# Weighted sums of a graph layer: eight steps' one-hot matrices built by one comparison

**Trace summary.** The page is one execution under the profiler, slowest core; times in us unless marked ns, Lnnn a source line. Parts: engine busy times, 40 slices in busy tenths (PEclk is TensorE's granted clock), DMA queues, the critical chain, the costliest instruction groups (busy, mean ns, idle before and its releaser), DMA issues. The chain is left out here.

```text
span 6291.2 us, 70301 instructions
## 1 busy us (share of the span) xinstructions
PE 4511.9 (72%) x18094; PEld 3089.8 (49%) x18094; DVE 3407.0 (54%) x8258; ACT 1068.0 (17%) x2462; POOL 2716.1 (43%) x2773
## 2 busy tenths in 40 slices
PE   0499578867967876569649376888499998778643
PEld 0257433335754543334448244677367764555542
DVE  7337355550027788789811446888622235777622
ACT  0123100013212000011323110000033341111111
POOL 1557767741013666457430402777300006555233
PEclk9999755659987766589869686666699999888776
DMA  4100033340115998756222201444300004222233
GB/s 154 55 2 2 2 99 106 106 123 23 44 51 176 306 301 279 233 168 198 91 79 73 74 7 49 125 126 126 88 1 0 0 15 121 82 80 77 69 105 106
DMA packets 407841, 616.72 MB, mean 98 GB/s; under 512 B 76553, under 2 KB 304285, under 8 KB 407108
## 3 DMA queue, kind: packets, MB, share of 16 engines
q0 software_dynamic: 124448, 324.61, 18.3%
q1 hardware_dynamic: 279908, 284.99, 14.4%
q10 hardware_dynamic: 3154, 3.20, 0.2%
HBM read 475.70 MB, written 137.50 MB: 97 GB/s over the span
## 5 line engine op out<-in xcount | busy, mean ns | idle before, releaser
L837 POOL DMA_INDIRECT m_rows<-support,far_at x440 | 421.6, 958 | 998.2 <-POOLq L97 737.7
L3883 POOL DMA_INDIRECT g_sp_rows<-h,src_at x440 | 455.6, 1035 | 398.3 <-POOLq L97 264.5
L3261 POOL DMA_INDIRECT g_sc_rows<-keyval,src_at x440 | 438.2, 996 | 348.4 <-DVE g1b_scores L3331 150.3
L847 PE MATMUL g_sums_bank<-g_sums_rows,g_sums_same 128*125 128x256 f32 x880 | 458.7, 635 | 103.5 <-DMA g_sums_rows<-h,far_at 43.9
L493 POOL DMA_INDIRECT records<-record,place_at x416 | 421.3, 1013 | 218.6 <-issue 125.0
L837 POOL DMA_INDIRECT g_sums_rows<-h,far_at x440 | 416.0, 946 | 149.7 <-issue 105.4
L3931 PE MATMUL g_sp_bank<-g_sp_rows,g_sp_same 128*125 128x264 f32 x880 | 432.7, 592 | 26.6 <-DVE g_sp_same L4003 25.9
L3280 PE MATMUL g_sc_pair<-g1q_parts,g_sc_near 125*128 x1320 | 303.9, 355 | 139.2 <-DVE g_sc_rows L3327 107.0
L847 PEld LDWEIGHTS g_sums_bank<-g_sums_rows,g_sums_same 128*125 128x125 f32 x880 | 204.8, 285 | 357.0 <-DVE g_sums_same L853 298.9
L847 PE MATMUL m_half<-m_rows,m_same 128*125 128x256 f32 x880 | 279.0, 419 | 58.1 <-DVE m_same L853 34.2
L879 DVE TENSOR_TENSOR g_total<-g_total,g_sums_bank 125x256 f32 x440 | 185.1, 421 | 228.4 <-PE g_sums_bank L847 223.5
(11 more groups left out here) (704 smaller groups left out, 9744.1 us busy)
## 6 DMA issues: line engine op xcount, KB each, us to landing
kept<-g_sc_rows SPq DMA_DIRECT2D x440, 128.0 KB
g_sp_rows<-kept SPq DMA_DIRECT2D x440, 128.0 KB, 2.3
xnT<-sorted_rows SPq DMA_DIRECT2D x80, 256.0 KB, 2.9
answer_rows<-f_answer SPq DMA_DIRECT2D x64, 256.0 KB, 2.2
g_sc_local_in<-local_rows SPq DMA_DIRECT2D x55, 250.0 KB
g_sp_local_in<-local_rows SPq DMA_DIRECT2D x55, 250.0 KB
answer_rows<-zero SPq DMA_DIRECT2D x1, 9856.0 KB
sorted_rows<-zero SPq DMA_DIRECT2D x1, 8192.0 KB
```

The lines of the kernel that those rows point to most:

```text
L837: nc.gpsimd.indirect_dma_start(self.rows[:, k, :], None, self.table, bass.IndirectOffsetOnAxis(ap=core.far_at[:, s:s + 1], axis=0)).then_i ...
L847: nc.tensor.matmul(self.halves[s % slots], self.same[:, s % self.RING, :], self.rows[:, s % self.SLOTS, :], start=True, stop=True).then_in ...
L3261: nc.gpsimd.indirect_dma_start(rows[:, k, :], None, table, bass.IndirectOffsetOnAxis(ap=core.src_at[:, s:s + 1], axis=0)).then_inc(gathere ...
L3883: nc.gpsimd.indirect_dma_start(self.rows[:, k, :], None, self.table, bass.IndirectOffsetOnAxis(ap=core.src_at[:, s:s + 1], axis=0)).then_i ...
```

**Starting point.**

| what | value |
|---|---|
| median of three runs | 6286.8 us |
| the profiled execution: time, span | 6292.97 us, 6291.2 us |
| weighted sums, first comparison to last add's start | 2733.7 to 3034.5 us |
| comparison of one step (L3529), 440 of them | 338 to 350 ns, median 342 |
| add (L3536), 440 of them | 417 to 427 ns, median 426 |
| granted TensorE clock, 2733 to 2760 us | 0.92 |
| granted TensorE clock, 2760 to 3031 us | 1.00 |
| VectorE busy, 2850 to 2900 us | 47.44 us of 50 |
| TensorE busy, 2850 to 2900 us | 47.14 us of 50 |
| GpSimd busy, 2850 to 2900 us | 37.95 us of 50 |

**Task.**

```python
xn = _layernorm(x, axis=-1)
x = x + _L1_gnn_ref(xn, edge_index, ...) + _L1_mix_ref(...)

def _L1_gnn_ref(...):                       # H = 4 heads of D = 64
    ...
    scores = jnp.einsum('ehd,ehd->eh', Q[dst], mod_k) / D ** 0.5
    seg_max = jax.ops.segment_max(scores, dst, num_segments=N)
    ex = jnp.exp(scores - seg_max[dst])
    denom = jax.ops.segment_sum(ex, dst, num_segments=N)
    w = ex / denom[dst]
    agg = jax.ops.segment_sum(w[:, :, None] * V[src], dst, num_segments=N)
```

**Modification.** One comparison over 128 x (8 x 125) elements makes the one-hots of a whole group, from the PSUM ramp repeated eight times and the positions of the group's edges repeated 125 times each. It is a tensor-with-tensor comparison in place of one with a value per partition. The one-hots stand in two halves of eight steps. The first group is made before the loop; the next one follows the second add of each group. TensorE waits for a comparison once in eight steps.

```diff
-    SLOTS, BANKS, RING, AHEAD = 24, 7, 16, 8
+    SLOTS, BANKS = 24, 7
...
-        same = ph.sb("same", [W, RING, P])
+        same = ph.sb("same", [W, 2, GROUP, P])
...
-                pe.wait_ge(same_set, s + 1)
+                if s % GROUP == 0:
+                    pe.wait_ge(same_set, s // GROUP + 1)
...
-            def compare(s):
-                if s >= RING:
-                    v.wait_ge(summed, s - RING + 1)
-                nc.vector.tensor_scalar(same[:, s % RING, :], ramp[:, 0:P], core.local[:, s:s + 1], None, ALU.is_equal).then_inc(same_set, 1)
+            def compare(g):
+                shape = [W, GROUP, P]
+                if g >= 2:
+                    v.wait_ge(summed, GROUP * (g - 1))
+                nc.vector.tensor_tensor(same[:, g % 2], bcast_mid(ramp[:, 0:P], shape), bcast_last(core.local[:, g * GROUP:(g + 1) * GROUP], shape),
+                                        ALU.is_equal).then_inc(same_set, 1)
...
-            for s in range(AHEAD):
-                compare(s)
+            compare(0)
             for s in range(STEPS):
-                if s + AHEAD < STEPS:
-                    compare(s + AHEAD)
                 add(s)
+                if s % GROUP == 1 and s // GROUP + 1 < GROUPS:
+                    compare(s // GROUP + 1)
                 if s % GROUP == 2 and s // GROUP + 1 < GROUPS:
                     tiles.load(s // GROUP + 1)
```

More of the change, by code:

```diff
@@ L3518, in _ @@
                     pe.wait_ge(beside, s // 2 + 1)
-                pe.wait_ge(same_set, s + 1)
+                if s % GROUP == 0:
+                    pe.wait_ge(same_set, s // GROUP + 1)
                 if s >= BANKS:
                     pe.wait_ge(added, s - BANKS + 1)
-                nc.tensor.matmul(banks[s % BANKS][0:P, 0:D + heads], same[:, s % RING, :], rows[:, s % SLOTS, :], start=True, stop=True).then_inc(summed, 1)
+                nc.tensor.matmul(banks[s % BANKS][0:P, 0:D + heads], same[:, s // GROUP % 2, s % GROUP, :], rows[:, s % SLOTS, :], start=True, stop=True).then_inc(summed, 1)
         @block.vector
         def _(v):
-            def compare(s):
-                if s >= RING:
-                    v.wait_ge(summed, s - RING + 1)
-                nc.vector.tensor_scalar(same[:, s % RING, :], ramp[:, 0:P], core.local[:, s:s + 1], None, ALU.is_equal).then_inc(same_set, 1)
+            def compare(g):
[4 more added lines that the diff above has]
+                                        ALU.is_equal).then_inc(same_set, 1)
             def add(s):
```

**Forecast.** The prediction took VectorE's chain of waiting adds, 0.64 us a step, to bound the weighted sums, with TensorE not slower. Large comparisons add 44 us, the shorter start returns about 1: 6287 + 43 = 6330 us, range 6308 to 6350.

**After the run.** About level: a run takes 0.44% more time than it did.

| | median, us | range, us | runs |
|---|---|---|---|
| before | 6284.71 | 6275.94 to 6290.76 | 8 |
| after | 6312.77 | 6301.16 to 6319.94 | 8 |

The ratio is 1.0044, with a 95% interval of 1.0033 to 1.0055: the kernel became 28 us slower.

A forecast was written before the change was run, and what follows sets the result against it.

The forecast's parts named there:

- The small comparisons cost nothing: In the weighted sums, each 0.34 us comparison lies wholly in the add chain's wait; taking 440 away gives nothing back.
- The large comparison costs 0.82 us for each of 54 groups, 44 us: In the weighted sums, the pair of adds around each large comparison is 1.46 us apart in place of 0.64.
- The shorter start gives back about 1 us: At the start of the weighted sums, one comparison of 1.19 us replaces eight, giving back about 1 us.
- Nothing hides the 43 us: In the weighted sums, TensorE, up to seven banks ahead and not slower than the adds, hides none of the 43 us.
- the one longer step in eight: In the weighted sums' loop, this step shrinks with the fewer instructions in the range's lower part; no separate size given.
- its starting point of 6286.8 us: Whole-kernel time to which the prediction added 43 us, written there as 6287.
- the chain's 0.64 us might be TensorE's pace: Weighted sums: adds catch up, 84 us of freed VectorE time give perhaps 20 us, 6267 us; 0.06 for faster by over 0.2%.
- the granted clock might dip: In the weighted sums, TensorE idles more and its clock, 1.00 in most of the stage, could dip; no size given.

The follow-up runs named there:

- the other four: Follow-up kernels: before without register loads, 6273.31 us; changed without them, 6313.63; before without comparisons in the loop, 6286.21; changed with comparison two adds earlier, 6308.82.

**Why the prediction was right in its direction and its range, and 17 us too high.**

The main cause of the measured 28 us: the adds, one a step, form a chain in which each waits for the one before, 0.64 us a step, and a comparison of eight steps (1.19 us) between two of them holds it up by 0.81 us, 54 times, 44 us, while the 440 small comparisons had lain in the chain's waits for nothing. Against it stands something that the change gave back by the way: once in eight steps VectorE loads the next eight tile numbers into registers, 0.60 us. That load had lengthened one step in eight by 0.31 us, 17 us over the stage, and now runs in the shadow of the large comparison. With the loads taken out of both kernels the stage took 285.4 us in the old form and 328.9 in the new one, 43.5 us more (in the median times, 6273.3 and 6313.6, 40.3 us more); with the loads in, 300.8 and 328.1, 27.3 us more, and the times 6284.7 and 6312.8, 28 us more.

- **The small comparisons cost nothing: right.** With 424 of the 440 taken away the kernel took 6286.2 us against 6290.6, a ratio of 0.9996 (0.9987 to 1.0006), and adds with nothing between them still came every 0.64 us, 0.43 busy and 0.21 idle. VectorE was 95% busy before, and yet its throughput was not the limit: a good part of the busy share was work in the shadow of a wait.
- **The large comparison costs 0.82 us for each of 54 groups, 44 us: right in mechanism, near in size.** The pair of adds around it is 1.45 us against 0.64, so 0.81 us. The two kernels without loads differ by 40.3 us in their medians and by 43.5 us in the stage.
- **The shorter start gives back about 1 us: it didn't.** From the first comparison to the first add it was 2.7 us after the change (2721.8 to 2724.5) against 2.3 before (2733.7 to 2736.0).
- **"Nothing hides the 43 us": this step failed.** The prediction carried the rest of the loop over unchanged, except that it left room in its lower range for the one longer step in eight to shrink "with the fewer instructions". That step went wholly, and for another reason. The kernel before without the register loads took 6273.3 us against 6290.6, 17.3 us less; the changed kernel without them took 1.0043 of the kernel before, with them 1.0044. So the load cost 17 us before and nothing after. 44 - 17 = 27 us is what the stage's trace shows (328.1 us against 300.8), and the times show 28. The forecast stood 17 us too high, 2 of them from its starting point of 6286.8 us. That the measured 6312.8 us lies in the range of 6308 to 6350 at all is in part luck: its lower end had room for the longer step, but not for the reason that removed it.
- **That the chain's 0.64 us might be TensorE's pace, so that the adds catch up: it isn't, and they don't.** After the change TensorE made eight steps in 4.66 us, 0.58 us each, while the adds behind the large comparison stayed 0.62 to 0.64 us apart. With the large comparison moved two adds earlier, TensorE's waits for comparisons fell from 69.1 to 11.5 us, it waited for adds instead, and the stage kept its length, 327.9 us against 328.1.
- **That the granted clock might dip as TensorE idles more: it didn't.** It was 1.00 in every stretch from 2760 us to the end of the stage after the change as before, with TensorE busy 38 to 40 us of 50 in place of 47.

The Trainium skill, in Perfetto Trace Analysis, section Optimizing Scalar/DVE Operations, says that grouping into larger operations can improve throughput if the engine is saturated. The trace agrees that the grouped operation is cheaper to run (1.19 us for eight steps against 2.7), but the engine, at 95% busy, was not saturated in the sense that matters, and the time rose.

What stays open: the 0.21 us from the end of one add to the start of the next that waits for it is read from the traces; a kernel whose adds don't wait for each other wasn't tried. Behind the first steps of the stage, two adds now and then stand about 0.35 us further apart than their place explains: 3 times in the stage of the kernel before (one is 3030.95 to 3031.94 us, in the last group, where no load stands), 6 times after the change, and 2 to 7 times in the traces of the other four. No run explains these; because of them a difference of two stages can miss the sum of its parts by one or two microseconds.

**What to carry to other kernels.**

Where an engine's instructions form a chain with waits, ask what fits into each wait: a small independent operation in each wait was free here however busy it made the engine look, and the same work in one large piece delayed the chain by most of its length (0.81 of 1.19 us). Measure the distance from start to start of the chained instructions, with and without the other work between them, before counting busy time as a cost. When one step in a fixed number is longer and the profile names as the cause an engine that was done already, look for an instruction that isn't counted as busy, such as a register load, and ask what the change puts ahead of it.

**What the runs showed of the hardware.**

- A load of eight tile numbers into registers took 0.596 us on VectorE's queue. It ran while an earlier, longer vector operation was still executing: behind one of 1.19 us it cost nothing, behind an add of 0.43 us it made the step 0.27 to 0.31 us longer.
- An add that waits for the add before it started 0.64 us after it, while an independent comparison behind the same add started after 0.34 us. The Trainium skill, in VectorE: DVE Perf Modes, section The DRAIN you can't avoid, reports eight copies that take the same time with a semaphore after each and with one after the last, so that the semaphore costs nothing extra. It doesn't say whether its copies wait for one another. Here, where the next instruction does wait, it starts 0.3 us later than one that doesn't, and the measurement decides.
- The comparison of 128 x 1000 elements took 1192 ns with its ramp in PSUM and 1193 ns in layer 2 with its ramp in SBUF.
